# Attention scores with key tokens on the partitions, a two-step maximum, and probabilities that need no transpose

### Which function is being tuned?

```python
q = x @ Wq.T + bq                 # x: 8 x 64 x 512, after a layernorm
k = context @ Wk.T + bk           # context: 8 x 1601 x 384
v = context @ Wv.T + bv
attn = jnp.einsum('bihd,bjhd->bhij', q, k) * SCALE
attn = jax.nn.softmax(attn, axis=-1)
out = jnp.einsum('bhij,bjhd->bihd', attn, v)
return out.reshape(B, NQ, IN_DIM) @ Wo.T + bo
```

### What was edited?

- Scores are computed with 124 tokens on the partitions and 2 x 64 queries in the columns: 26 matmuls of 64 columns for a pair, over 96 rows. The rows are three stacks of 32: high, low and high half of the keys against high, high and low half of the queries. The stacks are put together by DMAs, 12 for each step and 12 for each batch's queries.
- The maximum is taken in two steps: VectorE over the 13 tiles, a transpose on TensorE, VectorE over the tokens, a matmul that spreads the maxima over the partitions, a copy by ScalarE, and a subtraction by VectorE from the scores in PSUM, into one of two SBUF buffers. The exponential reads the buffer.
- The probabilities have the tokens on partitions, so both DMA transposes go. High and low half stand side by side as 128 columns of weights, and one matmul of 65 columns for each head and tile gives both; the two halves of the result are added afterwards.
- Key evictions are of 128 partitions at once, no longer of two times 64. The copies that place the queries go, and ScalarE makes the high half of the context in place of VectorE.
- The next pair's scores wait for the subtraction, no longer for the exponential. The batches are written out without a loop.

```diff
-        def pair_scores(g, par, n):
-
-            for i, q in enumerate((qcur_hi, qcur_lo)):
-                mm = nc.tensor.matmul(scores[:, n, 0:CH], q[:, par, g, :], kx[:, g, n * CH:(n + 1) * CH],
-                                      start=i == 0, stop=i == 1)
-            return mm
+        def pair_scores(pe, b, g):
+
+            q = 4 * b + g // 2
+            for half in range(2):
+                pe.wait_ge(k3_in[half][g % 2], 96 * (q + 1))
+            if g == 0:
+                pe.wait_ge(q_in, 192 * (b + 1))
+            for t in range(NT):
+                for s in range(2):
+                    mm = nc.tensor.matmul(st[:, t * P + 64 * s:t * P + 64 * s + 64],
+                                          k3[0:96, 4 * (q % 2) + 2 * (g % 2) + s, t * TK:(t + 1) * TK],
+                                          q3[0:96, b % 2, 2 * g + s, :], start=True, stop=True)
+            mm.then_inc(s_full, 1)
+
+        def turn_maxima(pe, n):
+
+            pe.wait_ge(tile_mx_ok, n)
+            nc.tensor.transpose(turned, tile_mx[0:TK, :], ident[0:TK, 0:TK]).then_inc(turned_ok, 1)
+
+        def maxima_row(pe, n):
+
+            pe.wait_ge(mx_ok, n)
+            nc.tensor.matmul(row_mx, mx[:, 0:1].to_broadcast([P, TK]), ident, start=True, stop=True).then_inc(row_full, 1)
 
         def pair_values(g, bank):
 
             for t in range(NT):
-                w = P if t < NT - 1 else LAST
-                for a in (0, 1) if t == 0 else (1, 0):
-                    pt, f = (pt_hi[:, g % 2], slice(0, 4 * HD + 1)) if a == 0 else (pt_lo[:, g % 2], slice(2 * HD, 4 * HD + 1))
-                    mm = nc.tensor.matmul(bank[:, f], pt[0:w, t, :], vx[0:w, t, g, f],
-                                          start=t == 0 and a == 0, stop=t == NT - 1 and a == 0)
+                w = TK if t < NT - 1 else LAST
+                for s in range(2):
+                    mm = nc.tensor.matmul(head_of(bank, s), pp[0:w, 2 * t + s].rearrange("p a q -> p (a q)"),
+                                          vx[0:w, t, g, VH * s:VH * s + 2 * HD + 1], start=t == 0 and s == 0, stop=t == NT - 1 and s == 1)
             return mm
...
-                    pe.wait_ge(exp_ok, i * NP + (g + 1))
...
+                    pe.wait_ge(diff_ok, i * NP + (g + 1))
+                    if g < NP - 1:
+                        pair_scores(pe, i, g + 1)
...
-        LAG = 2
+        TURN, ROW, EXP = ("turn", 0), ("row", 0), ("exp", 0)
+
+        def plan_of(g, final):
...
+            at = {4: 1, 7: 3}[len(jobs)]
+            return jobs[:at] + [TURN] + jobs[at:at + 1] + [ROW] + jobs[at + 1:at + 2] + [EXP, pv] + jobs[at + 2:]
...
+        def row_kept(act, n):
+
+            act.wait_ge(row_full, n)
+            if n > 1:
+                act.wait_ge(diff_ok, n - 1)
+            nc.scalar.copy(mx_row[0:TK, :], row_mx).then_inc(mx_row_ok, 1)
...
+        def low_rows(act, done, bank):
+
+            act.wait_ge(ring_free, done)
+            nc.scalar.copy(low_half, heads_of(bank)[64:128, :, HD:2 * HD + 1]).then_inc(low_half_ok, 1)
...
+        def exponentials(act, n):
+            act.wait_ge(diff_ok, n)
+            nc.scalar.activation(pair_of(n), pair_of(n), ACT.Exp, scale=SCALE / (WS * WS)).then_inc(exp_ok, 1)
...
+                return nc.vector.scalar_tensor_tensor(kst[:, 1, n // 2, t], ring[:, bank, 0:CH], bqk[:, 1, c:c + 1],
+                                                      kst[:, 0, n // 2, t], ALU.add, ALU.subtract)
...
-            nc.vector.tensor_reduce(mx[:, par:par + 1], scores[:, :, 0:CH], AX.XY, ALU.max).then_inc(mx_ok, 1)
...
+        def tile_maxima(dve, n):
 
             dve.wait_ge(s_full, n)
+            nc.vector.tensor_reduce(tile_mx[0:TK, :], st.rearrange("p (t q) -> p q t", t=NT), AX.X, ALU.max).then_inc(tile_mx_ok, 1)
+
+        def pair_max(dve, n):
+
+            dve.wait_ge(turned_ok, n)
+            nc.vector.tensor_reduce(mx[:], turned, AX.X, ALU.max).then_inc(mx_ok, 1)
+
+        def less_max(dve, n):
+
+            dve.wait_ge(mx_row_ok, n)
+            if n > 2:
+                dve.wait_ge(p_lo_ok, n - 2)
+            nc.vector.tensor_tensor(probs2[0:TK, n % 2].rearrange("p (t q) -> p t q", t=NT), st.rearrange("p (t q) -> p t q", t=NT),
+                                    mx_row[0:TK, :].unsqueeze(1).to_broadcast([TK, NT, P]), ALU.subtract).then_inc(diff_ok, 1)
...
+        def finish_step(dve, i, g):
+
+            use, high = i * PER_B + PRE + 5 * g + 3, i * PER_B_HI + PRE + 4 * g + 3
+            dve.wait_ge(ring_full, use + 1)
+            pair_out(dve, i, g, ring[:, use % RING, :])
+            dve.wait_ge(hi_ok, high + 1)
+            lo_job(fillers(g)[3], (use + 1) % RING).then_inc(ring_free, 1)
...
-            with pe.Fori(0, TT - 1) as j:
-                for par in (0, 1):
-                    batch(j * 2 + par, par, False)
+            for i in range(B - 2):
+                batch(i, i % 2, False)
```

More of the change, by code:

```diff
@@ L30 @@
 NCH = 4
[L31 to L35, removed]
+TK = 124
+NT = -(-NKV // TK)
+TP = NT * TK
+CH = TP // NCH
+LAST = NKV - (NT - 1) * TK
+assert NCH * CH == TP
 TT = B * NQ // P
@@ L41 @@
 EPS = 1e-5
-VF = 4 * HD + 2
+VH = 2 * HD + 2
+VF = 2 * VH
 VJOBS = [(0, 2), (2, 2), (4, 2), (6, 1), (7, 2), (9, 1), (10, 2), (12, 1)]
@@ L57, in perceiver_kernel @@
         scores, ring = banks[:, 0:NCH, :], banks[:, NCH:, :]
+        flat = scores.rearrange("p n f -> p (n f)")
+        st, turned, row_mx = (flat[0:TK, 0:NT * P], flat[:, NT * P:NT * P + TK], flat[0:TK, (NT + 1) * P:(NT + 2) * P])
         ctx_raw = sb("ctx_raw", [P, KC * TP])
@@ L76, in perceiver_kernel @@
         e_mem = sb("e_mem", [P, 2, KD, D], F16)
[L79 to L86, removed]
+        q3 = sb("q3", [P, 2, H, NQ], F16)
+        kst = sb("kst", [P, 2, 2, 2 * CH], F16)
+        probs2 = sb("probs2", [P, 2, NT * P])
+        probs = probs2[:, 0]
+        pp = sb("pp", [P, 2 * NT, 2, 64], F16)
+        p_hi, p_lo = pp[0:TK, :, 0, :], pp[0:TK, :, 1, :]
+        tile_mx = sb("tile_mx", [P, P])
+        mx_row = sb("mx_row", [P, P])
         o_all = sb("o_all", [P, B, NP * HD])
@@ L120, in perceiver_kernel @@
         VA = KD * (P + 1)
+        rows = late(TT * D).rearrange("p (t n) -> p t n", t=TT)
         lin = late(2 * D).rearrange("p (i n) -> p i n", i=2)
-        neg = late(2 * D).rearrange("p (i n) -> p i n", i=2)
-        va = [late(VA) for _ in range(2)]
         assert at[0] <= kw
-        rows = late(TT * D, kw).rearrange("p (t n) -> p t n", t=TT)
-        va += [late(VA) for _ in range(2)]
+        neg = late(2 * D, kw).rearrange("p (i n) -> p i n", i=2)
+        va = [late(VA) for _ in range(4)]
         v_aug = [v.rearrange("p (c f) -> p c f", c=KD) for v in va]
@@ L177, in perceiver_kernel @@
         ring_full, hi_ok, ring_free = sem("ring_full"), sem("hi_ok"), sem("ring_free")
-        s_full, s_max, mx_ok, exp_ok = sem("s_full"), sem("s_max"), sem("mx_ok"), sem("exp_ok")
-        o_low_ok = sem("o_low_ok")
-        p_hi_ok, p_lo_ok = sem("p_hi_ok"), sem("p_lo_ok")
[L181 to L185, removed]
+        s_full, mx_ok, exp_ok = sem("s_full"), sem("mx_ok"), sem("exp_ok")
+        tile_mx_ok, turned_ok, row_full, mx_row_ok, diff_ok = (
+            sem(n) for n in ("tile_mx_ok", "turned_ok", "row_full", "mx_row_ok", "diff_ok"))
+        k3_in = [[sem(f"k3_in{half}{pair}") for pair in range(2)] for half in range(2)]
+        low_half_ok, o_sum_ok, rinv_ok = sem("low_half_ok"), sem("o_sum_ok"), sem("rinv_ok")
+        p_hi_ok, p_lo_ok = sem("p_hi_ok"), sem("p_lo_ok")
+        q_in = sem("q_in")
         PRE = TT + KD + 2 * NCH + len(VJOBS)
@@ L197, in fillers, with chunk_of, head_of, heads_of @@
             hf = 1 if g < 4 else 0
-            jobs = [("k", 2 * hf + r // 2, 2 * (r % 2)), ("k", 2 * hf + r // 2, 2 * (r % 2) + 1)]
-            return jobs + [("v", hf) + v for v in VJOBS[2 * r:2 * r + 2]]
+            v0, v1 = (("v", hf) + v for v in VJOBS[2 * r:2 * r + 2])
+            return [v0, ("k", 2 * hf + r // 2, 2 * (r % 2)), ("k", 2 * hf + r // 2, 2 * (r % 2) + 1), v1]
+        def chunk_of(i, g):
+            return 4 * i + 2 + g // 2
+        def head_of(bank, s):
+            return bank[:, s * (2 * HD + 1):(s + 1) * (2 * HD + 1)]
+        def heads_of(bank):
+            return bank[:, 0:2 * (2 * HD + 1)].rearrange("p (s f) -> p s f", s=2)
         P3 = ((0, 0), (0, 1), (1, 0))
@@ L239, in jobs_of @@
             return FINAL[g] if final and g in FINAL else fillers(g)
-        LAG = 2
+        TURN, ROW, EXP = ("turn", 0), ("row", 0), ("exp", 0)
+        def plan_of(g, final):
+            jobs, pv = jobs_of(g, final), ("pv", g)
+            if final and g == NP - 1:
+                return jobs + [pv]
+            if len(jobs) == 2:
+                return jobs[:1] + [TURN] + jobs[1:] + [ROW, pv, EXP]
+            if len(jobs) == 3:
+                return jobs[:1] + [TURN] + jobs[1:2] + [ROW] + jobs[2:] + [EXP, pv]
+            at = {4: 1, 7: 3}[len(jobs)]
```

(161 more changed lines are left out.)

139 lines of the change are left out of this document (41 added, 98 removed).

### What did one profiled run look like?

The page is one execution under the profiler, slowest core; times in us unless marked ns, Lnnn a source line. Parts: engine busy times, 40 slices in busy tenths (PEclk is TensorE's granted clock), DMA queues, the critical chain, the costliest instruction groups (busy, mean ns, idle before and its releaser), DMA issues.

```text
span 793.9 us, 16320 instructions
## 1 busy us (share of the span) xinstructions
PE 755.6 (95%) x6188; PEld 519.6 (65%) x6188; DVE 621.3 (78%) x1175; ACT 463.8 (58%) x578; POOL 313.7 (40%) x120
## 2 busy tenths in 40 slices
PE   4999999999899999979999999999998879999998
PEld 2567777777577777757777777777775546644443
DVE  7669988988598889858978987899888776774443
ACT  5557776767476677657677767778784532120110
POOL 2316534734363464426534743656334522200000
PEclk9999999999999999999999999999999979998999
DMA  8414686577647765864686487587884521101211
GB/s 313 129 30 93 94 212 110 100 146 165 81 92 171 155 103 109 196 83 88 134 194 101 88 181 157 116 195 146 175 155 92 134 68 54 54 1 57 102 53 53
DMA packets 225533, 94.90 MB, mean 120 GB/s; under 512 B 218664, under 2 KB 218792, under 8 KB 223664
## 3 DMA queue, kind: packets, MB, share of 16 engines
q1 hardware_dynamic: 225456, 93.83, 55.7%
HBM read 38.24 MB, written 1.05 MB: 49 GB/s over the span
## 4 chain that ended last, share of the span: by engine, by line
PE 76%; DVE 14%; issue 4%; ACT 4%; DMA 1%; SPq 0%; POOL 0%; DVEq 0%; ACTq 0%; POOLq 0%
PE banks L287 56%; PE banks L1014 9%; PE banks L1024 7%; DVE mx L1234 3%; DVE kv_mem L1222 2%; DVE kv_mem L1227 1%; PE banks L1039 1%; DVE qcur_hi L1261 1%; ACT kv_mem L1119 1%; DVE kv_mem L273 1%; DMA kv_mem<-in_wq 1%; PE banks L486 1%; PE banks L469 1%; ACT probs L1142 1%; PE banks L408 1%
## 5 line engine op out<-in xcount | busy, mean ns | idle before, releaser
L953 POOL TENSOR_TENSOR p_lo<-probs,p_hi 128x1604 f16<-128x1604 f32 x64 | 206.6, 3228 | 316.0 <-ACT p_hi L1136 264.4
L1119 ACT ACTIVATE kv_mem<-banks,bqk 64x401 f16<-64x401 f32 x256 | 150.5, 588 | 127.2 <-PE banks L287 125.5
L1222 DVE SCALAR_TENSOR_TENSOR kv_mem<-banks,bqk,kv_mem 64x401 f16<-64x401 f32 x256 | 162.8, 636 | 49.1 <-ACT kv_mem L1119 44.6
L287 PE MATMUL banks<-wkv_hi,ctx_hi 128*128 128x256 f16 (+1 forms) x624 | 170.1, 273 | 0.0
L287 PE MATMUL banks<-wkv_hi,ctx_lo 128*128 128x256 f16 (+1 forms) x624 | 170.0, 272 | 0.0
L287 PE MATMUL banks<-wkv_lo,ctx_hi 128*128 128x256 f16 (+1 forms) x624 | 170.0, 272 | 0.0
L287 PE MATMUL banks<-ctx_hi,wkv_hi 128*128 128x401 f16 x384 | 128.7, 335 | 1.8 <-DVE kv_mem L1222 1.7
L287 PE MATMUL banks<-ctx_hi,wkv_lo 128*128 128x401 f16 x384 | 128.1, 334 | 0.0
L287 PE MATMUL banks<-ctx_lo,wkv_hi 128*128 128x401 f16 x384 | 128.1, 334 | 0.0
L1142 ACT ACTIVATE probs<-banks,nmx 128x1604 f32<-128x1604 f32 x64 | 102.2, 1597 | 43.4 <-DVE nmx L1236 39.7
L1234 DVE TENSOR_REDUCE mx<-banks 128x1 f32<-128x1604 f32 x64 | 116.5, 1820 | 11.6 <-PE banks L1014 11.4
(11 more groups left out here) (157 smaller groups left out, 1029.5 us busy)
## 6 DMA issues: line engine op xcount, KB each, us to landing
ctx_raw<-in_ctxt SPq DMA_DIRECT2D x24, 802.0 KB, 5.4
ctx_raw<-in_we SPq DMA_DIRECT2D x8, 1024.0 KB, 4.9
xs<-in_x SPq DMA_DIRECT2D x4, 256.0 KB, 4.4
kv_mem<-in_wq SPq DMA_DIRECT2D x1, 1024.0 KB, 7.3
pt_hi<-p_hi SPq DMA_TRANSPOSE x64, 4.0
pt_lo<-p_lo SPq DMA_TRANSPOSE x64, 3.9
ctx_raw<-in_wop SPq DMA_DIRECT2D x1, 1024.0 KB, 5.1
ctx_raw<-in_wk SPq DMA_DIRECT2D x1, 1024.0 KB, 7.7
```

The lines of the kernel that those rows point to most:

```text
L287: mm = nc.tensor.matmul(dst, (lh, ll)[a], (rh, rl)[b], start=first and i == 0, stop=last and i == n - 1)
L953: nc.gpsimd.tensor_tensor(p_lo[:, 0:TP], probs[:], p_hi[:, 0:TP], ALU.subtract).then_inc(p_lo_ok, 1)
L1119: a = nc.scalar.activation(kx[r, 2 * c + i, n * CH:(n + 1) * CH], ring[r, bank, 0:CH], ACT.Identity, bias=bqk[r, 1, c:c + 1])
L1222: d = nc.vector.scalar_tensor_tensor(kx[o, 2 * c + i, t], ring[r, bank, 0:CH], bqk[r, 1, c:c + 1], kx[r, 2 * c + i, t], ALU.add, ALU.subtract)
```

### What were the times without the change?

| | |
|---|---|
| time, median of 3 runs | 794.94 us (791.37 to 796.42) |
| profiled execution, its own time and its span | 795.71 us, span 793.9 us |
| TensorE matmul busy | 755.6 us (95%) |
| VectorE busy | 621.3 us (78%) |
| ScalarE busy | 463.8 us (58%) |
| GpSimd busy | 313.7 us (40%) |
| chain that ended last | PE 76%, DVE 14%, issue 4%, ACT 4% |
| one step at 307.90 us on that chain: scores, two key projections, values of a pair | 1.37 us, 3.24 us, 1.13 us |

### What happened to the run time?

Change in run time: +18.6%.

The changed kernel takes 941.3 us (939.96 to 942.33) where the kernel before, measured beside it, takes 793.6 us: a ratio of 1.186 (95% interval 1.181 to 1.190), so it is slower by 148 us. The profiled execution has a span of 940.5 us. The forecast of 803 us, range 774 to 832, had the direction and missed most of the size.

The account below looks back on a forecast made before the run. TensorE, 95% busy, bounded the kernel where the change acts, but VectorE would decide the new step. 795 + 19 for longer steps - 9 for lost pauses = 805 us; predicted 803 us, range 774 to 832.

Parts of the forecast that it names:

- a pair's result: On VectorE, finishing a pair's output: 1.5 us of each step of about 8.55 us.
- a longer chain of 17.5 us for two steps: Subtraction, exponential, high half, GpSimd's low half (3.23 us), values, next scores, maxima again: about 17.5 us for two steps.
- The direction: Whole kernel: slower by over 1% chance 0.55, within 1% 0.20, faster by over 1% 0.25.
- let VectorE decide: VectorE's work sets the step: about 8.55 us in one chain, taken as 8.75 us.
- nothing lost on TensorE: TensorE gains nothing: values save about 0.35 us, transpose and spreading matmul cost some 0.4, scores priced as before.
- 0.3 us and 19 us: Steps of 8.75 us: 0.3 us more on average over 64 steps, plus 19 us.
- Values of a pair: On TensorE, 65 columns where 129 and 65 were streamed: about 0.35 us less of 1.13 us.
- the two float32 matmuls: On TensorE, the maximum's transpose and spreading matmul: some 0.4 us more.
- the scores: On TensorE, 26 loads of 124 columns, fewer columns streamed: priced as before, 1.37 us.
- The tile maxima and the subtraction: On VectorE, each reads 1664 columns: an estimated 1.9 us apiece, from 1.82 us of the old maximum.
- The key evictions: On VectorE, two in place of four of 636 ns: 1.27 us saved.
- The pauses of the loop: Two pauses of 4.5 us at the loop's turn, lost by unrolling the batches: 8.6 us saved.

### Why the forecast had the direction and missed the size

**The main cause.** The change ends each pair's result with two multiplications of 64 x 32 that read SBUF and write SBUF. Such a multiplication does not run beside GpSimd here: begun while GpSimd was idle it took 232 to 235 ns, begun while GpSimd worked it ended just behind GpSimd's instruction and took up to 3180 ns. In VectorE's order the subtraction of the maximum stands behind it, and the next low half, GpSimd's work of 3.34 us, hangs on that subtraction through the exponential and the high half. So each low half waits for the one before it, all in one step: rest of the multiplications behind GpSimd 0.3 us, value evictions 1.0, subtraction 1.9, exponential 1.6, a copy and the high half 1.7, low half 3.3, together 9.8, and 9.89 us measured from one to the next, against 8.52 us of TensorE's plain step before. Where GpSimd had a second instruction behind the low half the pair could be held twice, with steps of over 13 us. With the sum of the halves written to PSUM and the multiplications reading it there, each took 242 to 247 ns, the plain step fell to 8.88 us and the kernel from 941.3 to 868.7 us. Put alone into the kernel before, the same form raised it from 795 to 958 us in one run.

Not every VectorE instruction from SBUF to SBUF is held: the reciprocal of 64 x 2 just ahead of the multiplications took 157 to 159 ns all 64 times, 50 of them beside GpSimd. The Trainium skill's page "SBUF — State Buffer", section "Who interferes with whom", says that VectorE's second pair of SBUF ports is GpSimd's, that `copy`, `cast` and `tensor_scalar` can enter a mode that takes both pairs if their operands meet its conditions, and that the later one then blocks for the whole of the other. The trace agrees in the ends just behind GpSimd's, and in that the form with a PSUM operand isn't held.

**The step of the forecast that failed.** It took VectorE and GpSimd to work side by side: a pair's result was 1.5 us of fixed work on VectorE, and GpSimd's low half stood only in a longer chain of 17.5 us for two steps, 8.75 us each, through the values and the next scores. The additions and the reciprocal came to 0.6 us, but the two multiplications alone took 1.9 us in the mean and up to 4.7 us. That size was the lesser error: the chain that ran closes through VectorE's order within one step, at 9.89 us.

The trace of before held plain signs of it. VectorE's copies of queries, SBUF to SBUF, took 214 to 225 ns, but 1091 to 1368 ns the seven times that one began beside GpSimd. Its casts of the context took 995 to 997 ns alone and 1265 to 2241 ns the 14 times of 21 that they began beside GpSimd, each ending 0.85 us behind it:

```profile
L1267 DVE CAST ctx_hi<-ctx_raw x21: 995/1514/2241, 62.2 to 513.5; 128x1604 f16<-128x1604 f32 x21
```

**The direction.** That the kernel is slower came out as forecast, but not for the reasons given. The forecast let VectorE decide, with nothing lost on TensorE; with the stall lifted TensorE had 71% of the chain. So the direction was in good part luck. The forecast's sum is also off in itself: 8.75 us is 0.56 us over the 8.19 us that it took for a plain step, 36 us over 64 steps, where it adds 0.3 us and 19 us without saying why; against TensorE's 8.52 us it is 0.23 us. And its terms give 805 us, not 803. None of this comes near 941 us.

**The DMAs that were not priced.** The forecast has no term for the stacking of keys. Twelve DMAs a step on one queue at 0.63 us each are 7.5 us, and the twelve of a batch's queries as much again, so once in a batch the keys behind the queries came late: with the multiplications in PSUM TensorE waited 27.5 us for them, in seven waits. Behind such a wait TensorE was slower too: after one of 3.1 us its granted clock was 0.50 (1.2 GHz) from 349.5 to 355.3 us, where it had been 1.00 in the step before. Leaving out the queries' DMAs took the kernel from 868.7 to 830.7 us. In the changed kernel as it stands TensorE waits only 9.5 us for these keys, since the long steps leave the queue time; the queue became a limit as soon as the first one was lifted.

**TensorE's terms.** Values of a pair went from 1.13 to 0.81 us (forecast 0.35 less), the two float32 matmuls cost 0.54 us (0.4), the scores 1.45 us (1.37). One by one these are near, but together they are 0.3 us a step more where the forecast had none, and TensorE's plain step went from 8.52 to 8.88 us, 23 us over 64 steps. The fewer columns of the scores gained nothing, as forecast, because loads of 124 columns are slow: 136 to 145 ns in the mean of a run, 98 ns at 128 columns. With 128 columns loaded the scores took 0.82 us and the kernel 799.1 in place of 830.7 us. The Trainium skill's page "TensorE: Matmul & The Clock Gate", section "Weight-path perf modes — Fast Weight Load (FWL) and DoubleRow", says that the fast load is on when there are 128 weights that aren't float32; the trace agrees, with 98 ns against 136 ns in one run.

**Other terms.** The tile maxima and the subtraction took 1.89 and 1.88 us (forecast 1.9). The key evictions halved as forecast. The tail is unchanged, 166 us behind the last low half where it was 167. The pauses of the loop went. Not forecast: the first low half starts at 64.6 us in place of 54.3, so some 10 us are lost in the beginning; no run isolated them.

**The account.** Of 148 us, lifting the stall gives 72.6, leaving out the queries' DMAs 38.0, the wide loads 31.7, in this order, and 5 us are left at 799.1 us; by the ratios to the kernel before, each measured beside it, these are 74, 35, 32 and 6 us. In that last kernel the steps are no longer the loss: first to last low half take 567 us (572 before, 710 in the changed kernel), and the first still starts 9 us later. The order matters: each figure holds with those before it lifted. Lifting the narrow loads or the queries first was not tried. The last two runs leave out work that the result needs, so they show what it costs and not what a finished kernel would take. The granted clock of the profiled executions fell as well, from 0.98 to 0.94; its share of the 148 us was not isolated.

### What carries over to other kernels?

Before a VectorE instruction is moved from a PSUM operand to SBUF on both sides, look at what GpSimd does at that time and at what stands behind it in VectorE's order: 0.25 us of work can bring another engine's 3.3 us into the chain. Which forms are held has to be read from a trace: here a reciprocal of 64 x 2 was not, and multiplications, copies and casts were. In a trace such a stall doesn't show as a wait but as one shape with a wide spread of durations, so read least and most beside the mean. Count the DMAs of a step times their issue time on one queue, and keep weights at 128 columns, if need be by loading columns that nobody reads.

### What did the runs show of the hardware that was not expected?

- A VectorE multiplication of 64 x 32 from SBUF to SBUF took 232 to 235 ns when begun with GpSimd idle and up to 3180 ns when begun beside it, and 242 to 247 ns in either case when its input was in PSUM.
- A pair of such multiplications could be held by two GpSimd instructions in a row, 4.68 us in all.
- A VectorE reciprocal of 64 x 2 from SBUF to SBUF took 157 to 159 ns beside GpSimd as without it.
- Plain DMAs from SBUF to SBUF of 50.4 KB went out on one queue every 0.63 us, though each landed some 2.0 us after its issue.
- 26 score matmuls of 64 columns took 1.45 us with weights of 124 columns and 0.82 us with 128 (in 24 of them).
- Behind a wait of 3.1 us TensorE's granted clock was 0.50, from 349.5 to 355.3 us with the multiplications in PSUM.
